# The one-hots of two gather stages, compared against fp32 numbers instead of 16-bit ones

**Profile.** One profiled execution on the slowest core, in us unless ns is written; L12 is line 12 of the kernel. 1 busy time (PEld: TensorE's weight loads), 2 busy tenths in 40 slices (PEclk: granted clock), 3 DMA queues, 4 the chain that ended last, 5 costly groups with the idle time before them and its releaser, 6 DMA issues.

```text
span 1213.4 us, 14814 instructions
## 1 busy us (share of the span) xinstructions
PE 903.0 (74%) x3811; PEld 578.1 (48%) x3811; DVE 724.2 (60%) x2188; ACT 463.2 (38%) x1356; POOL 820.2 (68%) x814
## 2 busy tenths in 40 slices
PE   4877557968661899999988999976665566655666
PEld 2443334534330477777754433764444445444444
DVE  7885668956479899999975442652323333223332
ACT  7433412634320288888842432511211112111112
POOL 0077757777777777777770176577777777777773
PEclk9578977999895799999987999986767667666666
DMA  4433423343342243343421899321111112121112
GB/s 101 117 110 113 130 59 108 117 126 100 106 107 76 72 140 104 106 140 105 139 76 31 262 291 297 112 53 53 54 53 52 53 52 54 53 53 53 52 53 78
DMA packets 49711, 121.70 MB, mean 100 GB/s; under 512 B 15852, under 2 KB 26717, under 8 KB 46879
## 3 DMA queue, kind: packets, MB, share of 16 engines
q0 software_dynamic: 32480, 66.55, 20.4%
q1 hardware_dynamic: 16382, 51.85, 13.8%
q10 hardware_dynamic: 770, 2.37, 0.7%
HBM read 70.59 MB, written 50.10 MB: 99 GB/s over the span
## 4 chain that ended last, share of the span: by engine, by line
POOL 25%; DVE 22%; issue 9%; PE 9%; SPq 2%; DMA 2%; ACT 1%; ACTq 0%; POOLq 0%; DVEq 0%
POOL gathered L481 25%; DVE scratch L856 8%; DVE node_hot L933 3%; DVE place_val_a L851 3%; SPq L429 2%; PE ps L1233 2%; DVE place_hot L846 2%; DMA z_table<-spare 1%; DVE spare L756 1%; PE ps L1082 1%; PE ps L1131 1%; DVE spare L1019 1%; PE ps L1200 1%; PE ps L1136 1%; PE ps L1210 1%
## 5 line engine op out<-in xcount | busy, mean ns | idle before, releaser
L481 POOL DMA_INDIRECT gathered<-h_table,row_of x416 | 445.9, 1072 | 188.2 <-issue 120.1
L481 POOL DMA_INDIRECT gathered<-z_table,row_of x391 | 371.7, 951 | 187.3 <-issue 116.4
L1131 PE MATMUL ps<-node_hot,scratch 128*128 128x250 f32 x820 | 284.3, 519 | 149.5 <-ACT scratch L610 149.3
L933 DVE TENSOR_SCALAR node_hot<-iota_f,key_of 128x250 f32<-128x250 f32 x410 | 154.7, 383 | 281.6 <-PE ps L1131 274.2
L1131 PEld LDWEIGHTS ps<-node_hot,scratch 128*128 128x128 f32 x820 | 211.4, 266 | 222.1 <-issue 185.6
L1136 PE MATMUL ps<-node_hot,gathered 128*128 128x506 bf16 (+1 forms) x1248 | 239.8, 346 | 69.9 <-DMA gathered<-h_table,row_of 50.8
L610 ACT COPY scratch<-gathered 128x128 f32 x410 | 90.0, 294 | 347.6 <-SPq L442 335.4
L555 ACT ACTIVATE place_val_b<-place_hot,code_b 125x128 f16<-125x128 f16 x400 | 173.9, 520 | 103.4 <-DVE place_hot L846 103.4
L1136 PEld LDWEIGHTS ps<-node_hot,gathered 128*128 128x128 bf16 x1248 | 125.0, 102 | 172.9 <-issue 106.4
L547 ACT ACTIVATE scratch<-scratch,code_b 125x208 f16<-125x208 f16 (+1 forms) x328 | 114.4, 430 | 178.8 <-DVE scratch L871 178.8
L1102 PE MATMUL ps<-scratch,place_val_a 125*128 125x410 f16 x400 | 138.2, 345 | 2.4 <-DVE scratch L856 2.4
(11 more groups left out here) (211 smaller groups left out, 562.2 us busy)
## 6 DMA issues: line engine op xcount, KB each, us to landing
z_table<-spare SPq DMA_DIRECT2D x50, 448.0 KB
z_table<-zeros_z SPq DMA_DIRECT2D x19, 896.0 KB
gathered<-h_table,row_of POOLq DMA_INDIRECT x416, 2.7
gathered<-z_table,row_of POOLq DMA_INDIRECT x391, 2.5
z_table<-spare SPq DMA_DIRECT2D x50, 52.0 KB
z_table<-zeros_z SPq DMA_DIRECT2D x19, 104.0 KB
h_table<-gathered SPq DMA_DIRECT2D x1, 1092.0 KB
w_table<-spare SPq DMA_DIRECT2D x2, 512.0 KB, 7.7
```

The source lines that it names most:

```text
L481: pool.indirect_dma_start(place[0:n, :] if s == LAST else place.rearrange("p j d -> p (j d)"), None, z_table if s == LAST else h_table, ba ...
L933: V.tensor_scalar(node_hot_of[s][:, k % HOTS[s], :], (iota_f if s == LAST else iota_h)[:, 0:WIDE[s]], key_of[s][:, k:k + 1], None, ALU.is_ ...
L1131: last = T.matmul(psf[:, bass.ds(offs[i], WIDE[s])], stage[:, k % STAGES, :], node_hot_of[s][:, k % HOTS[s], :], start=False, stop=False, ...
```

**Timings so far.**

| what | value |
|---|---|
| time, median of three runs (lowest to highest) | 1212.92 us (1206.43 to 1214.2) |
| span of the profiled execution | 1213.4 us |
| TensorE matmuls, busy | 903.0 us (74%) |
| VectorE, busy | 724.2 us (60%) |
| GpSimd, busy | 820.2 us (68%) |
| ScalarE, busy | 463.2 us (38%) |
| node one-hots from the 16-bit numbers (L933), x416 | 108.4 us busy, 324 ns each; idle before them 26.6 us, 26.1 of it for TensorE |
| gathers of layer one (L481), x416 | 445.9 us busy, 1072 ns each |
| gathers of layer two (L481), x391 | 371.7 us busy, 951 ns each |
| matmuls with 506- and 250-wide bf16 one-hots (L1136), x1248 | 239.8 us busy, 346 ns each; idle before them 69.9 us, 50.8 of it for the gathers |

**Reference program.**

```python
h = jnp.maximum(_layernorm(x), 0.0)
# layer one
neigh = jax.ops.segment_sum(h[src], dst, num_segments=3125)
rst = (1.0 + eps[0]) * h + neigh
x = x + relu(relu(rst @ W1 + b1) @ W2 + b2)
h = jnp.maximum(_layernorm(x), 0.0)
# layer two: row, col = src, dst; W[r] = sum_b coef[r, b] * bases[b]
out = h @ w_self.T
msg = h[col] @ W[edge_type]
x = x + out.at[row].add(msg)
```

**Modification.** The iota row that the one-hot is compared with is read in fp32 in parts 0 and 1 as well; before, only part 3 (LAST) did. Part 2 keeps the 16-bit row. The output stays bf16 and the key stays an fp32 scalar for each partition, so the values are the same.

```diff
@@ node_hots(s, g) @@
                 for k in members(s, g):
                     if k >= HOTS[s]:
                         dve.wait_ge(nhot_used, CHUNKS_BEFORE[s] + k + 1 - HOTS[s])
-                    V.tensor_scalar(node_hot_of[s][:, k % HOTS[s], :], (iota_f if s == LAST else iota_h)[:, 0:WIDE[s]],
+                    V.tensor_scalar(node_hot_of[s][:, k % HOTS[s], :], (iota_h if s == 2 else iota_f)[:, 0:WIDE[s]],
                                     key_of[s][:, k:k + 1], None, ALU.is_equal).then_inc(nhot_ready, 1)
```

**Predicted.** The prediction took gathers to set the pace of parts 0 and 1, and added 1 us for the last one-hots, 1 us for stretches without waits and 1 us for slower gathers: 1213 + 3 = 1216 us, between 1208 and 1228 us.

**After the run.** Slower: a run takes 2.1% more time than it did.

The changed kernel takes 1237.74 us (median of four runs, 1236.55 to 1241.77). The kernel before takes 1210.51 us, the median of its four runs (1206.43 to 1214.2). The ratio is 1.0206, with a 95% interval of 1.0158 to 1.0254. So it is slower by 1.6 to 2.5%; the two medians lie 27.2 us apart. The profiled execution has a span of 1235.0 us against 1213.4 us, 21.6 us more. Its mean granted TensorE clock is 0.829 against 0.827, so the clock is not the reason. (The clock here is the share of full speed that TensorE was granted.)

A forecast was written before the change was run, and what follows sets the result against it.

The forecast's parts named there:

- The pace of parts 0 and 1 is set by the gathers: Parts 0 and 1: GpSimd busy with gathers 244.9 of 320 us; matmuls wait 50.8 us for rows, 10.5 for one-hots.
- Each one-hot gets 0.14 us dearer, 29 us in all: The 208 one-hots of parts 0 and 1: about 0.43 us each in fp32 against 0.29 us, 29 us more VectorE work.
- VectorE's waits and the ring of one-hots take up its extra time: Between about 100 and 352 us, VectorE's waits absorb the extra work and 11 or 13 buffered one-hots hide its latency.
- Seven one-hots at the end of part 1 cost 1 us, the stretches without waits another: From 352 us the chain runs through VectorE, 7 x 0.14 = 1 us; after 70 and 197 us, another 1 us.
- A busier VectorE adds 5 ns to each of 208 gathers, 1 us: Gathers of parts 0 and 1, 1069 ns each before, may slow by 5 ns each, adding 1 us on top.
- The other side: one element per cycle, 65 us more of VectorE work, about 1235 us: One-hots at about 0.6 us each exceed VectorE's waits, ending about 1235 us; slower by over 1% had chance 0.14.

**Why the prediction was wrong.**

**The main cause.** The gathers of layer one, which GpSimd issues and which set its pace, took 24.1 us more in sum (470.0 against 445.9 us), and the span grew by 21.6 us. The 208 gathers of parts 0 and 1 account for 23.3 us of it, and the first gather behind them starts 24.8 us later. They take longer because GpSimd is held while VectorE runs fast-form compares (the plain `tensor_scalar`) back to back, and fp32 makes each of these longer: a run of eight lasts 3.21 us where it lasted 2.29 us. One gather that met such a run took 4.33 us, where an undisturbed one takes 0.95 us. That it is the fast form and not VectorE's time was shown by giving the kernel before about 30 us more VectorE work in two ways: as a slow reduction it took 1194.04 us, 1.6% less than before, as 16-bit compares of the fast form 1240.31 us, 2.3% more. And the kernel with the fp32 one-hots, with a 16-number reduction behind each, took 1197.85 us. (These are to be compared with 1216.07 us, which the kernel before took beside them.)

How far the sum of the gathers goes straight into the end, by differences to the kernel before in the profiled executions:

| kernel | gathers of layer one, sum | difference | of it in parts 0 and 1 | span | difference |
|---|---|---|---|---|---|
| before | 445.9 us | | | 1213.4 us | |
| the change | 470.0 | +24.1 | +23.3 | 1235.0 | +21.6 |
| before + 16-bit compares | 474.1 | +28.2 | +26.7 | 1237.0 | +23.6 |
| before + reductions | 425.1 | -20.8 | -20.8 | 1188.6 | -24.8 |
| change, short reduction after each | 427.6 | -18.3 | -17.1 | 1195.3 | -18.1 |
| change, one-hots in the summing form | 424.0 | -21.9 | -21.5 | 1208.0 | -5.4 |

Each row is one execution, and the kernel before alone ranged from 1209.31 to 1221.67 us on the chip of the last four, so a few us between the two differences of a row mean nothing. Only the last line breaks the pattern, and there VectorE, with 140.4 us of one-hots, made GpSimd wait 15.6 us for the next part's row numbers.

The Trainium skill, "SBUF — State Buffer", section "Who interferes with whom", says that VectorE and GpSimd share one pair of SBUF ports, that a `tensor_scalar` in a two-port mode takes it for the whole instruction, and that `tensor_reduce` and the form that also writes its accumulator never do; section "SBUF: two separate sides" adds that GpSimd, locked out, cannot write the descriptors of its DMAs. What the runs did in parts 0 and 1 agrees: longer or more fast compares brought the mean gather of layer one from 1072 to 1130 and 1140 ns, reductions and the summing form brought it to 1019 to 1028 ns. In two things the measurements go another way than a hold for one instruction: the gather of 4.33 us was held through a whole run of eight compares of 483 ns each, and in part 2 runs of eight compares of 410 numbers, 2.0 us long, added at most 0.47 us to a gather. No run measured the ports themselves, so the port stays the page's explanation of what the runs show.

Point by point:

- *The pace of parts 0 and 1 is set by the gathers.* Right, and it is why this change was expensive: the first gather of part 2 came 24.8 us later, 23.3 us of it by the gathers' own length.
- *Each one-hot gets 0.14 us dearer, 29 us in all.* Nearly right: 483 against 355 ns, 0.13 us, and 26.1 us more busy time.
- *VectorE's waits and the ring of one-hots take up its extra time.* Right as far as it goes. About 30 us of slow reductions beside the old one-hots cost nothing. TensorE did wait 22.4 instead of 10.5 us for one-hots, but GpSimd waited no longer for TensorE (5.5 against 5.8 us).
- *Seven one-hots at the end of part 1 cost 1 us, the stretches without waits another.* Not to be told apart in the traces: the six one-hots there take 2.45 us in place of 2.07 us, so the first term was at most half of what was said.
- *A busier VectorE adds 5 ns to each of 208 gathers, 1 us.* This is the step that failed. On those 208 it was 112 ns each, 23.3 us (with the 208 of part 2, 24.1 us and 58 ns on the mean of 416), from a term that was there but had been sized without a look. The trace of the kernel before held the sign of it: its layer-one gathers took 1072 ns against 951 ns in layer two, where VectorE is mostly idle, and single gathers showed 2.44 us beside a run of eight one-hots. The 208 gathers of parts 0 and 1 stood 26.6 us over 0.95 us each, and the three runs that parted the fast compares took back 17 to 22 us of that (20.8, 21.5 and 17.1), so most of it was already being lost to VectorE. (The 24 us by which the gathers of part 2 exceed 0.95 us each stayed, at 23 to 26 us, in every run; what causes them was not tried.) Had the loss grown only as the one-hots' time did, from 61.8 to 87.9 us, 11 us would have been added. It grew twice as much, and why the holds grow faster than the compares is open.
- *The other side: one element per cycle, 65 us more of VectorE work, about 1235 us.* The time came out there by luck, for another reason. An fp32 one-hot took 483 ns, not 0.6 us, and all of them cost 26.1 us more, not 65. In the summing form they took 733 ns each and the kernel 1211.11 us, no slower than the kernel before.

**What to carry to other kernels.**

Where GpSimd issues the DMAs that set the pace, price a VectorE instruction by what it does to GpSimd before pricing its own time: compare the length of one GpSimd DMA instruction beside a busy and an idle VectorE, instance by instance, since a mean hides the few that take four times as long. Here the longest holds stood beside the longest runs: up to 3.39 us over 0.95 us beside eight fp32 one-hots in a row, up to 1.83 us beside four. Putting one short reduction between them, or a slower form while VectorE has time to spare, can pay. Whatever takes the gathers' place next (here VectorE's sort, with 140.4 us of one-hots) then sets how much.

**What the runs showed of the hardware that was not expected.**

Added work made the kernel faster: 53 reductions, 51 of them of 580 ns each, brought 1216.07 down to 1194.04 us. The reduction also helped where it stood ahead of a run of four 16-bit one-hots and left the run whole: beside such runs no gather was lengthened by more than 0.27 us, against up to 1.05 us before. That points to the whole stretch of fast compares, the sort's and the one-hots' together, and not only to the one-hots; no run changed the sort's compares alone.

That is not all of it. By the run that overlaps a gather most, eight 16-bit compares of 410 numbers on 125 partitions, 2.0 us in a row in part 2, never lengthened a gather by more than 0.47 us, where eight of 506 on 128 partitions did so by up to 1.94 us. Nor does a hold always last to the run's end: the gather of 2.44 us in the kernel before ended at 283.20 us, 0.1 us after the seventh of the eight one-hots it met, while the eighth was still running. Why one run holds GpSimd to its end and another does not was not tried.
